# A graph attention layer: one product for U and V, splits of two tiles, and the low half floats on VectorE

## The edit

One operation multiplies `haug` by both factors; the factor 64 goes into the exponential as the bias log 64. The high and the low half are made for two tiles in one operation, the low half by VectorE, two pairs of tiles after the product. GpSimd keeps only the casts. The largest |h| of a pair of tiles is no longer taken for every pair but for the first of a batch; in its place the set-up sums the squares of W's columns, and the verdict bounds those.

```diff
-    WHOLES = 8
+    LO_LAG = 7
+    WHOLES = 4
...
-        u_exp = sb(s, "u_exp", [P, tiles, HEADS], F32)
-        v_exp = sb(s, "v_exp", [P, tiles, HEADS], F32)
-        whole = [sb(s, f"whole{i}", [P, HEADS, 2 * AUG], F32) for i in range(WHOLES)]
+        uv_exp = sb(s, "uv_exp", [P, tiles, HEADS, 2], F32)
+        whole = [sb(s, f"whole{i}", [P, HEADS, 2, 2 * AUG], F32) for i in range(WHOLES)]
...
                 def slots(b, q):                                   # GpSimd
                     if not is_at(b, batches):
                         cast_unit(nc, pool, adj_rows, edge_dram, edge_cast, b, q)
-                    for t in range(tiles):
-                        at_lo = lagging(b, q, t, HI_LAG, tiles)
-                        if at_lo:
-                            split_lo(*at_lo)
...
-                def split_hi(b, q, t):                             # ScalarE
-                    if t % 4 == 0:
-                        act.wait_ge(uv_stored[t // 4], 16 * (b + START))
-                    act.wait_ge(whole_done, done(tiles * b + t))
-                    nc.scalar.activation(half_of(t, 0), whole[t % WHOLES][:].rearrange(
-                        "p h (k e) -> p h k e", k=2), ACT.Copy).then_inc(hi_done, 1)
+                def split_hi(b, q, r):
+                    if r % 2 == 0:
+                        act.wait_ge(uv_stored[r // 2], 16 * (b + START))
+                    act.wait_ge(whole_done, done(tiles * b + 2 * r + 1))
+                    nc.scalar.activation(half_of(r, 0), whole_of(r), ACT.Copy).then_inc(hi_done, 1)
...
-                    for n, factor in ((0, u_exp), (1, v_exp)):     # VectorE
-                        last = nc.vector.scalar_tensor_tensor(
-                            out=whole[t % WHOLES][:, :, n * AUG:(n + 1) * AUG], in0=haug[q][:, t, :, :],
-                            scalar=SCALE, in1=factor[:, t, :].unsqueeze(2).to_broadcast([P, HEADS, AUG]),
-                            op0=ALU.mult, op1=ALU.mult)
+                    both = [P, HEADS, 2, AUG]
+                    nc.vector.tensor_tensor(
+                        whole[t // 2 % WHOLES][:, :, t % 2, :].rearrange("p h (k e) -> p h k e", k=2),
+                        haug[q][:, t, :, :].unsqueeze(2).to_broadcast(both),
+                        uv_exp[:, t, :, :].unsqueeze(3).to_broadcast(both), ALU.mult
+                        ).then_inc(whole_done, 1)
+
+                def split_lo(b, q, r):
+                    dve.wait_ge(hi_done, done(pairs * b + r))
+                    nc.vector.tensor_tensor(half_of(r, 1), whole_of(r), half_of(r, 0), ALU.subtract
+                                            ).then_inc(lo_done, 1)
...
-                        at_max = lagging(b, q, r, SUM_LAG, pairs)
-                        if at_max:
-                            take_pair_max(*at_max)
+                        if r == SUM_LAG and inside:
+                            take_first_max(b, q)
                         at_uv = lagging(b, q, r, UV_LAG, pairs)
                         if at_uv:
                             for t in (2 * at_uv[2], 2 * at_uv[2] + 1):
                                 make_uv(at_uv[0], at_uv[1], t)
+                        at_lo = lagging(b, q, r, LO_LAG, pairs)
+                        if at_lo:
+                            split_lo(*at_lo)
...
+                pe.wait_ge(w_squared, 1)                           # set-up block
+                for k in range(KC):
+                    last = nc.tensor.matmul(column_ps[:, 0:DIM], ones[:], w_square[:, k, :],
+                                            start=k == 0, stop=k == KC - 1)
+                last.then_inc(columns_made, 1)
...
+                nc.vector.tensor_tensor(w_square[:], wx[:, :, 0:DIM], wx[:, :, 0:DIM], ALU.mult
+                                        ).then_inc(w_squared, 1)
...
+                dve.wait_ge(columns_made, 1)
+                nc.vector.tensor_reduce(column[:], column_ps[:, 0:DIM].rearrange("p (h e) -> p h e", h=HEADS),
+                                        axis=AX.X, op=ALU.max)
```

More of the change, by code:

```diff
@@ L24 @@
 from contextlib import ExitStack
+import math
 import concourse.bass as bass
@@ L40 @@
 NO_EDGE = -1e9
-MAX_DST, MAX_SRC, MAX_H, MIN_H = 4.0, 40.0, 16.0, 0.25
+MAX_DST, MAX_SRC, MAX_COLUMN, MIN_H = 3.75, 40.0, 1.5625, 0.25
 START = 24
@@ L120, in build @@
         neg_d = sb(keep, "neg_d", [P, batches * HEADS * tiles], F32)
-        eps = sb(keep, "eps", [P, 2], F32)
+        eps = sb(keep, "eps", [P, 3], F32)
+        column = sb(keep, "column", [P, HEADS], F32)
         extremes = sb(keep, "extremes", [P, 3, HEADS], F32)
@@ L139, in build @@
                         bias_b, gamma_b, beta_b, eps, extremes, any_edge, x_rows, xt, x_loaded,
-                        stats)
+                        stats, column)
             rows_block(nc, sb, ps, sem, batches, tiles, groups, x_rows, adj_rows, wx, ident32, rho,
@@ L146, in build @@
                     rho, neg_d, eps, any_edge, turned)
-        verdict_block(nc, sb, ps, sem, extremes, any_edge, verdict)
+        verdict_block(nc, sb, ps, sem, extremes, any_edge, verdict, column)
         general_block(nc, sb, ps, sem, batches, tiles, all_tiles, x_rows, adj_rows, out_rows, h_dram,
@@ L152, in setup_block @@
 def setup_block(nc, sb, ps, sem, W, a_src, a_dst, bias, gamma, beta, wx, eps_row, ident32,
-                bias_b, gamma_b, beta_b, eps, extremes, any_edge, x_rows, xt, x_loaded, stats):
+                bias_b, gamma_b, beta_b, eps, extremes, any_edge, x_rows, xt, x_loaded, stats, column):
     tiles = xt[0].shape[1]
@@ L161, in setup_block @@
         v_ps = ps(s, "v_ps", [P, KC, 256], F32)
+        ones = sb(s, "ones", [P, P], F32)
+        w_square = sb(s, "w_square", [P, KC, DIM], F32)
+        column_ps = ps(s, "column_ps", [P, 512], F32)
         loaded, broadcast = sem(s, "loaded"), sem(s, "broadcast")
@@ L165, in setup_block @@
         projected = sem(s, "projected")
+        w_squared, columns_made = sem(s, "w_squared"), sem(s, "columns_made")
         with nc.Block() as block:
@@ L192, in _ @@
                 nc.gpsimd.memset(eps[:, 1:2], HEAD_EPS)
+                nc.gpsimd.memset(eps[:, 2:3], math.log(SCALE))
+                nc.gpsimd.memset(ones[:], 1.0)
                 nc.gpsimd.memset(extremes[:], 0.0)
@@ L218, in _ @@
                 last.then_inc(projected, 1)
+                pe.wait_ge(w_squared, 1)
[3 more added lines that the diff above has]
+                last.then_inc(columns_made, 1)
             @block.vector
             def _(dve):
+                dve.wait_ge(loaded, 16 * HEADS)
+                nc.vector.tensor_tensor(w_square[:], wx[:, :, 0:DIM], wx[:, :, 0:DIM], ALU.mult
+                                        ).then_inc(w_squared, 1)
                 dve.wait_ge(transposed, 1)
@@ L265, in rows_block @@
         batch_max = sb(s, "batch_max", [P, 3, HEADS], F32)
-        pair_max = sb(s, "pair_max", [P, pairs, HEADS], F32)
+        first_max = sb(s, "first_max", [P, HEADS], F32)
         t_ps = [ps(s, f"t_ps{i}", [P, KC, 2 * P], F32) for i in (0, 1)]
@@ L281, in rows_block @@
         hi_done, lo_done, max_done = sem(s, "hi_done"), sem(s, "lo_done"), sem(s, "max_done")
-        pair_max_done = sem(s, "pair_max_done")
+        first_max_done = sem(s, "first_max_done")
         rows_stored = [sem(s, f"rows_stored{q}") for q in (0, 1)]
@@ L286, in rows_block, with half_of, whole_of @@
         STORES = 3
-        def half_of(t, l):
-            return tables[:, :, t, :].rearrange("p h (k l e) -> p h k l e", k=2, l=2)[:, :, :, l, :]
+        def half_of(r, l):
+            two = tables[:, :, 2 * r:2 * r + 2, :].rearrange("p h t (k l e) -> p h (t k) l e", k=2, l=2)
+            return two[:, :, :, l, :]
+        def whole_of(r):
+            return whole[r % WHOLES][:].rearrange("p h t (k e) -> p h (t k) e", k=2)
         def at(b):
@@ L326, in _ @@
                             pairs_added, sum_made, sum_copied, exps_done, whole_done, hi_done, lo_done, max_done,
-                            pair_max_done):
+                            first_max_done):
                     pool.sem_inc(one, START)
@@ L336, in _ @@
                 last.then_inc(ones_made, 1)
[L338 to L342, removed]
                 def slots(b, q):
@@ L346, in slots @@
                         cast_unit(nc, pool, adj_rows, edge_dram, edge_cast, b, q)
-                    for t in range(tiles):
-                        at_lo = lagging(b, q, t, HI_LAG, tiles)
-                        if at_lo:
-                            split_lo(*at_lo)
                 for b in range(batches):
                     slots(b, b % 2)
-                slots(batches, 0)
             @block.sync
@@ L362, in store_uv @@
                 def store_uv(b, g):
-                    wait_apart(sp, lo_done, done(tiles * b + 4 * g + 3), passed)
+                    wait_apart(sp, lo_done, done(pairs * b + 2 * g + 1), passed)
                     cols = slice(16 * g * AUG, 16 * (g + 1) * AUG)
```

(51 more changed lines are left out.)

## The computation

```
h      = relu(layernorm(x))
hh     = einsum('bnd,hde->bhne', h, W)                 # 4 heads x 64
e_src  = hh . a_src[h, 0];  e_dst = hh . a_dst[h, 0]   # adj is 0 or 1: type 1 alone occurs
weight = leaky_relu(e_src[i] + e_dst[j], 0.01);  -1e9 where adj[i, j] == 0
dst    = softmax_j(weight) @ hh + bias
y      = relu(dst) + hh, normalised over the 64 columns of a head, * ln_gamma + ln_beta
out    = x + y
```

## Where the time went without the edit

| What | Value |
|---|---|
| Median of three runs | 1699.72 us |
| The profiled execution, its own time | 1701.95 us |
| Its span | 1700.1 us |
| Set-up, then first product of the rows stage | 0 to about 24 us |
| Rows stage, last store landed and edges stage begins | about 382 us |
| GpSimd's issues of the casts | 23.3, 58.1, 101.6, 142.3, 183.1, 229.5, 268.7, 309.4 us |
| 260 to 310 us: VectorE, ScalarE, TensorE, GpSimd busy | 44.29, 33.97, 38.23, 23.44 of 50 us |
| VectorE's successive 0.42 us operations of L610 start | 0.34 us apart (198.40, 198.74) |
| DMA share, 310 to 350 and 350 to 400 us | 0.96, 0.99 |
| VectorE over the span | 1528.4 us (90%) |

### One profiled run, no edit

How to read it: one execution, slowest core, us unless ns; L and a number is a source line. 1 busy time by engine, 2 the same in 40 slices (tenths; PEclk the granted TensorE clock), 3 DMA queues, 4 the chain that set the end, 5 groups by cost and what they waited for, 6 DMA issues and landing times. The chain is left out here.

```text
span 1700.1 us, 44098 instructions
## 1 busy us (share of the span) xinstructions
PE 1366.5 (80%) x17836; PEld 1198.6 (71%) x17836; DVE 1528.4 (90%) x2730; ACT 1297.9 (76%) x1265; POOL 173.7 (10%) x180
## 2 busy tenths in 40 slices
PE   3887787724999888799879988898889799889890
PEld 2444444414988888698878877888888698888880
DVE  3888698856899899989989998999899989999994
ACT  2666676738998788888869887888788788878800
POOL 0344354540000000000000000000000000000000
PEclk9889999966999899899989998999899899989995
DMA  6688879798249665956765596759565924444201
GB/s 139 174 241 248 249 212 269 210 297 249 64 89 158 140 161 132 187 128 175 125 126 152 149 156 137 153 131 164 138 181 124 171 102 150 101 102 152 75 2 50
DMA packets 215630, 262.02 MB, mean 154 GB/s; under 512 B 147144, under 2 KB 147536, under 8 KB 204880
## 3 DMA queue, kind: packets, MB, share of 16 engines
q1 hardware_dynamic: 212880, 225.62, 43.8%
q0 software_dynamic: 2560, 33.56, 19.1%
HBM read 253.12 MB, written 106.70 MB: 212 GB/s over the span
## 5 line engine op out<-in xcount | busy, mean ns | idle before, releaser
L992 PE MATMUL m_ps<-uv,mask 128*128 128x130 f16 x8192 | 1026.0, 226 | 82.7 <-DVE other L1034 82.4
L994 PE MATMUL m_ps<-uv,other 128*128 128x130 f16 x8192 | 1025.4, 227 | 1.2 <-issue 1.2
L917 ACT ACTIVATE bits<-s_row,neg_now 128x2048 int8<-128x2048 f32 x504 | 973.3, 1995 | 7.9 <-DMA s_row<-score_cols 4.4
L992 PEld LDWEIGHTS m_ps<-uv,mask 128*128 128x128 fp8e4 x8192 | 829.9, 102 | 115.6 <-issue 115.6
L994 PEld LDWEIGHTS m_ps<-uv,other 128*128 128x128 fp8e4 x8192 | 825.2, 101 | 0.4 <-issue 0.4
L1028 DVE TENSOR_TENSOR mask<-bits,at 128x1024 int32<-128x1024 int32 x256 | 310.8, 1215 | 17.1 <-PE m_ps L994 11.4
L1034 DVE TENSOR_TENSOR other<-mask,at 128x1024 int32<-128x1024 int32 x256 | 311.0, 1215 | 0.0
L986 PE MATMUL m_ps<-lone,eps_row 1*128 1x260 f16 x512 | 81.6, 279 | 122.7 <-DMA lone<-h_sum 50.8
L1051 DVE SCALAR_TENSOR_TENSOR parts<-m_ps,rho_now,v_part 128x130 f32<-128x130 f32 x512 | 144.2, 343 | 32.8 <-ACT v_part L926 32.7
L340 POOL TENSOR_TENSOR tables<-whole,tables 128x520 f16<-128x520 f32 x128 | 154.1, 1207 | 185.9 <-ACT tables L465 185.2
L508 PE MATMUL h_ps<-wx,normed_t 128*128 128x296 f32 x512 | 155.5, 452 | 21.1 <-DVE score L600 21.1
(11 more groups left out here) (77 smaller groups left out, 989.7 us busy)
## 6 DMA issues: line engine op xcount, KB each, us to landing
uv_rows<-tables SPq DMA_DIRECT2D x32, 1040.0 KB, 8.4
uv<-uv_rows SPq DMA_DIRECT2D x32, 1040.0 KB
edge_pairs<-adj_dram POOLq DMA_DIRECT2D x32, 1024.0 KB, 13.9
s_row<-score_cols SPq DMA_DIRECT2D x32, 1024.0 KB, 7.4
h_rows<-haug SPq DMA_DIRECT2D x8, 2080.0 KB
h_own<-h_rows SPq DMA_DIRECT2D x8, 2080.0 KB, 18.4
xt<-x_dram SPq DMA_DIRECT2D x8, 2048.0 KB, 19.4
y<-x_dram SPq DMA_DIRECT2D x8, 2048.0 KB, 19.2
```

The costliest lines, as they stand in the source:

```text
L917: one = nc.scalar.activation(of_node(bits[q][:].bitcast(I8), j), s_row[q][:], ACT.Sign, scale=-1.0, bias=neg_now[q][:, j:j + 1])
L992: nc.tensor.matmul(sums[:, it, 0:COLS], tile_of(mask[u % 2], j, it), uv[q][:, j, 0:COLS], start=False, stop=False)
L994: last = nc.tensor.matmul(sums[:, it, COLS:2 * COLS], tile_of(other[u % 2], j, it), uv[q][:, j, COLS:2 * COLS], start=False, stop=j == til ...
```

## On the chip

The edit cost 3.0% of the run time.

The changed kernel took 1749.15 us (median of four runs, 1748.49 to 1750.69) against 1698.83 us before on the same chip (median of four, 1697.84 to 1700.71): a ratio of 1.0297, interval 1.0278 to 1.0317. It is 50 us slower. The span of the profiled execution is 1748.9 us.

The account below looks back on a forecast made before the run. VectorE was taken to bound the rows stage, its steady state a wash; boundaries 3, stage end 4, casts 4 and set-up 1 us made +12 on 1699.7, cut to +10 for slack: 1710 us, range 1694 to 1725.

Parts of the forecast that it names:

- The side: Whole kernel: slower at 0.62, faster at 0.22, within 0.2% at 0.16.
- the burst of casts: Start of rows stage: two unspaced GpSimd casts run at once beside a load of x, adding 4 us.
- the boundaries of batches: Between batches: ScalarE's doubled high half between two normalisations adds perhaps 0.5 us at seven boundaries, 3 us.
- the end of the rows stage: Batch 7's last low half comes later, turning loads queue behind its store; the end moves some 4 us.
- the set-up: Set-up before the rows stage: gets about 1 us more.
- VectorE's work in the steady state: Rows stage, batch of 16 tiles: VectorE durations go from 22.2 to 21.1 us, 1.1 less.
- lost overlap: VectorE, each batch: 15 fewer operations overlapping by some 0.08 us lose about 1.2 us, making the steady state a wash.
- contention with GpSimd: Rows stage: first product's extra 177 ns read as VectorE operations stretched during GpSimd's low half, which goes away.
- The strongest way to the other side: Rows stage: contention costs more than one line's mean shows; without it the stage gains 10 us, 1690 us; faster 0.22.

## Afterwards

### Why the prediction was wrong

It said 1710 us and a range up to 1725; measured were 1749.15 us. The side was right and most of the mechanisms were named; one term of the sum was several times too small. By stretches of the two profiles: the first two batches are 35.6 us longer, where the burst of casts had been given 4; the five after them 7.0 us, where the boundaries of batches had been given 3; the end of the rows stage 5.4 us, forecast 4; the set-up nothing, forecast 1; and 0.8 us behind the rows stage.

**The main cause is the burst of casts.** GpSimd's low halves stood between its issues of the adjacency's casts and spaced them by some 40 us. With the low halves on VectorE nothing holds GpSimd back but the rule of two casts in flight, and all eight are issued by 88 us. Meanwhile VectorE waited 45.1 us for two loads of x, against 9.2 us before. With the edge bytes loaded untransposed in both, one wait that spaces the casts again took the changed kernel from 1746.98 to 1713.20 us. A burst put into the kernel before, in two groups of four casts and with nothing else of the change, took that from 1687.26 to 1727.08 us. So a burst costs 33.8 us in the changed kernel and 39.8 us in the kernel before.

**The step that failed: the price of the burst, 4 us.** The prediction saw that two casts would run at once from the start, beside a load of x for which VectorE already waited 9.17 us, and added 4 us. The mechanism was this one, the size was 34 us. The estimate asked how long two casts share the DMA engines with one load; it should have asked how long casts never stop. The DMA queues of the changed kernel from 24 to 138 us (packets, MB, share of 16 engines' time):

```profile
DMA packets 6720, 19.19 MB, mean 168 GB/s; under 512 B 1290, under 2 KB 1291, under 8 KB 6162
## 3 DMA queue, kind: packets, MB, share of 16 engines
q0 software_dynamic: 640, 8.39, 68.4%
q1 hardware_dynamic: 6074, 10.73, 26.4%
```

The casts (q0) take 68.4% of the engines' time, SyncE's transfers (q1) 26.4% for 10.73 MB. The 8.39 MB of the casts are the bytes written: a cast turns 512 rows of 2048 int32, 4.19 MB, into 1.05 MB, so the eight read 33.6 MB. From 24 to 58 us of the changed kernel, while VectorE waits for the first load of x, the shares are these:

```profile
q0 software_dynamic: 254, 3.39, 92.7%
q1 hardware_dynamic: 770, 1.55, 11.9%
```

The two add up to more than all, so packets of the two queues overlap in time on an engine. By these numbers, as an estimate, a packet of the casts held its engine for 2.0 us (0.927 x 34 x 16 / 254) and one of SyncE's for 0.08 us. The Trainium skill's page "DMA: Bandwidth & Descriptors", section "Queues, rings and completion order", says that each engine goes round between the queues it has work for and drains a whole packet at a time. If the packets that the profile counts are those, the queue whose packets take longer gets the larger share; the trace agrees in direction. The loads of x issued at 20.33 and 74.49 us let VectorE go on at 58.5 and 112.2 us, 38 us later. How long the eight loads of x took to land, changed kernel and kernel before:

```profile
DMA to landing us min/median/max: 9.7/10.9/38.1
```

```profile
DMA to landing us min/median/max: 10.0/19.4/19.8
```

In the changed kernel six of the eight have no cast beside them, and their like takes about 11 us; beside one cast, before, it is 19.4 us, and beside casts back to back 38 us.

The step looked up the price of one meeting and not how many meetings there would be, and the trace of before had what it takes. Its queues from 24 to 103 us, in which two casts run:

```profile
q1 hardware_dynamic: 6582, 11.77, 42.9%
q0 software_dynamic: 160, 2.10, 25.4%
```

That is, as an estimate, 10.0 us of all 16 engines for a cast (0.254 x 79 / 2), so 80 us for eight that don't stop; the changed kernel has 9.7 us for each (0.684 x 114 / 8), and its casts run from 23 to about 106 us. Two loads of x and a batch's stores fall into that time.

**Right: VectorE's work in the steady state.** The forecast was 22.2 us a batch against 21.1, with the gain eaten by lost overlap. Over five batches VectorE was busy for 175.7 us before and 176.4 us with the low half moved and the casts spaced. One product over 520 numbers took 688 ns (670 forecast), the low half of two tiles 1230 ns (1215 forecast).

**Wrong: that equal work means an equal batch.** Besides the burst the forecast had 8 us: 3 at the boundaries of batches, 4 at the end, 1 for the set-up. With the casts spaced, the changed kernel was 25.9 us above the kernel before, both with untransposed edge bytes (28.4 us between the profiled spans, which the parts here add up to). Its batches were longer for the same work of VectorE: 43.7 us against 41.6 us (218.3 and 207.8 us over five). The end of the rows stage, from the last batch's reciprocal, was 8.8 us longer, and 8.3 us lie behind the rows stage, for a reason that wasn't found. The boundary itself, from the reciprocal to the sum that opens the next batch, grew by about 0.4 us between the unedited kernels (4.3 to 4.7 us), near the 0.5 forecast.

Most of this goes with the low half on VectorE. Giving the low half of two tiles back to GpSimd, which again spaces the casts, took the time from 1713.20 to 1689.05 us, and 18.3 of these 24.2 us lie in the same five batches, 218.3 against 200.0 us. VectorE had 31.8 us less to do there, and 13.7 us of it came back as waits, mostly for TensorE's transposes.

What the forecast lacked is the time inside a batch. From the kernel before to the one with spaced casts, VectorE's waits over five batches grew from 31.5 to 41.4 us: for TensorE's transposes from 19.7 to 29.4 us, for loads of x from nothing to 4.2 us. The granted clock was 0.90 against 0.95 and the matmuls took 167.8 against 158.8 us, but the clock is not the whole of it: with the burst instead, and no cast beside these five batches, the clock was 0.87, the matmuls took 170.3 us, and the batches took 214.9 us, 3.4 less. So 7.1 of the 10.5 us stand without any cast beside them, and 3.4 come with the casts. A mechanism that fits the traces is that VectorE now takes the low half between two copies that TensorE waits for, where the old contention fell mostly on the products; this is argued, and no run separates the order of the work from the clock that goes with it.

**Right in kind, unseen in size: contention with GpSimd.** The strongest way to the other side was that contention costs more than the mean of one line shows. It was there: with the low half on GpSimd in steps of two tiles, the product took 859 ns on the mean against 688 ns alone. But to be rid of it was worth less than the 1230 ns operations put in its place. The Trainium skill's page "SBUF — State Buffer", in the section "Who interferes with whom", says that a VectorE instruction with two inputs in SBUF contends with a GpSimd instruction that reads SBUF, and that such contention is an exclusive lock. The trace of the kernel before agrees: a product that lasts 0.42 us alone lasted 1.38 us when it began at 201.25 us, just after a GpSimd operation of 1.14 us had begun at 201.21 us.

**The rest of the change is worth nothing here.** The one product, the steps of two tiles and the dropped search for the largest |h| together, with the low half on GpSimd, made 1689.05 us against 1687.26 us. They took 31.2 us off VectorE over five batches (175.7 to 144.5 us), which made these 7.8 us shorter, and the edges stage begins 4.7 us earlier; some 7 us were lost behind the rows stage, again without a reason found. The sum of the parts: 33.8 + 24.2 + 1.8 = 59.8 us, the measured 59.7 us of the pair with untransposed edge bytes. It adds up because each part is the difference of two neighbouring runs. Between the unedited kernels it is 50 us, and how the 9 us less are shared among the parts wasn't tried.

### What to carry to other kernels

Before work is taken off an engine that also issues transfers, list what its order of work was spacing: an idle issuer with a queue of independent transfers issues them all at once. Give such transfers a wait on the progress of the stage that they run beside, so that the urgent loads find free engines. And equal busy time on the engine that seems to bound a stage is no forecast of an equal stage: ask what waits behind the place where the new operation is put.

### What the runs showed of the hardware

- Casts issued by GpSimd took the larger share of the DMA engines while a load of x issued by SyncE was under way: 92.7% against 11.9% of the engines' time, from 24 to 58 us of the changed kernel. The load took 38.1 us to land, where such a load took about 19.4 us beside one cast and about 11 us beside none.
- A cast of 4.19 MB of int32 to 1.05 MB took 9.7 to 10.0 us of all 16 DMA engines, whether the casts were some 40 us apart or back to back (estimates from the shares of the queues); the profile counts the bytes written.
- Under such a burst the issue of a transfer on SyncE can itself last long: 34.00 us for one store of 320 KB that took 5.17 us without the burst, and 20.25 us for the store of `h_rows` in the changed kernel, against 0.38 us before. What stands behind it in SyncE's order is issued later too.
- The same 580 matmuls of the rows stage were busy for 158.8 us at a granted clock of 0.95 and for 167.8 us at 0.90, and for 170.3 us at 0.87; VectorE's busy time was the same to 0.7 us in all three, and the five batches took 207.8, 218.3 and 214.9 us.
